# Rotated q and k, added and turned by TensorE in PSUM

## The chip, the cores and the metric

The kernel runs on all 8 cores of one Trainium2 chip. Each core computes one of 8 batch elements and no core waits for another. The time is the device time of the slowest core in microseconds, the median over several executions; below it are the compute engines of a core: TensorE (PE in the rows, PEld its weight loads), VectorE (DVE), ScalarE (ACT), GpSimd (POOL). Each works through its own instructions in order, and semaphores tie them together.

## What is computed

The reference is a small network of two layers, each an attention and a feed-forward block. The change lies in the attention of the second layer, on 512 tokens of width 128 with 16 heads of 64:

```python
qkv = jnp.einsum('btc,oc->bto', x, wqkv)
q, k, v = jnp.split(qkv, 3, axis=-1)
q, k, v = (to_heads(q), to_heads(k), to_heads(v))
q = _rmsnorm(q, q_norm_w)      # x / sqrt(mean(x^2) + 1e-6) * w
k = _rmsnorm(k, k_norm_w)
q = _rope(q, cos, sin)         # [x1 cos - x2 sin, x1 sin + x2 cos]
k = _rope(k, cos, sin)
attn = jnp.einsum('bhtd,bhsd->bhts', q, k) * scale
attn = jnp.where(causal, attn, -jnp.inf)
attn = jax.nn.softmax(attn.astype(jnp.float32), axis=-1)
out = jnp.einsum('bhts,bhsd->bhtd', attn, v)
```

## The kernel before

The second attention goes through 8 rounds. A round r is one half of the tokens (256, as two blocks of 128 on the partitions; rounds 0 to 3 the first half, 4 to 7 the second) and four heads. Each round has three projected tiles of 128 x 512 f32 in PSUM: queries (kind or a = 0), keys (1) and values (2). Five pieces of work on successive rounds overlap in a software pipeline written out by hand: loops over a step s on every engine do, for instance on TensorE, the scores of round s, the row maxima's scores of round s + 1, turns of rounds s + 1 and s + 2, and projections of round s + 3. In the first steps (the fill, from about 104 us) there is little to overlap.

The way of one query or key tile before the change:

- TensorE projects it (`project`, six matmuls of 256 columns) into PSUM bank 6 (the first rounds use others too).
- ScalarE copies it to SBUF (`copy_tile`, L637, into `qraw[a]`) and squares it (`square_tile`, L644). VectorE sums the squares by head (`sum_squares`, L1603), ScalarE makes the inverse root of each sum (`root_unit`, L650 and L654, into `rinv`).
- The cosine part, the tile times a table: of the queries by VectorE, read from PSUM (`cosines`, L1594), of the keys by GpSimd from `qraw` (`key_cosines`, L460). Both go into `rot1[a]`.
- The sine part by GpSimd, in two halves since the halves of a head change places (`sine_part`, L453 and L454, into `rot2[a]`).
- GpSimd adds the two (`rotate`, L469) and multiplies by the inverse root (L474) into `zn`, of which there are two, by the round's parity.
- TensorE turns the tile: four 128 x 128 f32 transposes into PSUM bank 7 (`turn_part`, L1079). ScalarE writes its high part in bf16 (`high_part`, L659), VectorE the remainder (`low_part`, L1609).

The rest of a round: `rows1` gives scores for the row maxima, which VectorE takes (`unit_max`, L1627); `turn_max1` (L1142) turns the maxima and ScalarE negates them (L672); `columns` gives the scores the other way round in two score tiles (four in rounds 4 to 7), of which ScalarE takes the exponential twice (`exponents`, L682 and L683) and VectorE the low part of the weights (`low_weights`, L1634); `values1` multiplies by the values, and VectorE divides (`attention_rows`, L1642 and L1643).

The order of ScalarE at the place that matters: the exponentials of the first score tile of the next round, then `copy_tile` and `square_tile` of the query tile two rounds further on, then the exponentials of the second score tile, a high part, then the square and the copy of the key tile. The order of VectorE: `low_weights` of the first score tile, `cosines`, a maximum. Matmuls go through one helper, so all have line L783; the value projection may start only when the key tile has been copied out of bank 6.

## Time and profile before

| | us |
|---|---|
| median of 3 runs | 302.76 |
| their range | 301.27 to 303.37 |
| the profiled execution | 302.14 |
| its span, on the slowest core (core 3) | 300.3 |
| spans of the 8 cores | 297.0 to 300.3 |

| engine, share of the span busy | us | instructions |
|---|---|---|
| PE | 251.1 (84%) | 2831 |
| DVE | 203.7 (68%) | 485 |
| ACT | 177.3 (59%) | 334 |
| POOL | 170.9 (57%) | 156 |

The busy shares are means over stages with different limits; the part that the diff touches goes from about 104 to 192 us. A busy time of TensorE contains modelled ends: several matmuls in a row overlap, and what a group costs is read from its start to the start of what follows. The granted clock is given as a share of 2.4 GHz.

### The profile page before, as it was taken

Reading aid. Unit: us, or ns where it says so; the run is one execution under the profiler, and the core shown is the slowest. Engines: PE = TensorE matmul, PEld = TensorE weight load, DVE = VectorE, ACT = ScalarE, POOL = GpSimd, SP = SyncE. Lnnn points to the kernel's source line nnn. Section 1 sums busy time; section 2 is a strip of 40 time slices with the busy share of each in tenths; the row PEclk is TensorE's granted clock in tenths of the full one; section 3 lists DMA queues with packets and bytes.
Section 4 is the critical chain, followed back from the end, with each engine's and each line's share of the span. In section 5 each row is a group of like instructions: output and inputs, shape, how many; then the busy total and the mean of one; then the engine's idle time right before and its main releaser. Section 6 shows DMA issues by size and latency. Waiting matters only on the chain. (4 is left out here: it accounts for less than half of the span.)

```text
span 300.3 us, 7157 instructions; the slowest of 8 cores (297.0 to 300.3 us)
## 1 busy us (share of the span) xinstructions
PE 251.1 (84%) x2831; PEld 184.6 (61%) x2831; DVE 203.7 (68%) x485; ACT 177.3 (59%) x334; POOL 170.9 (57%) x156
## 2 busy tenths in 40 slices
PE   6899873999788755877978877979899999999982
PEld 2355552666335243656756654759798787999981
DVE  5466382427677763889996899755966984668553
ACT  3458924355323374888974796765837568666660
POOL 2244069970000089999999849586702754656662
PEclk9799997799999996999995999999999999999998
DMA  5999842017000000000000001556300000000000
GB/s 146 256 174 172 215 146 72 2 25 118 0 0 2 0 1 3 0 2 0 3 2 0 2 2 54 169 179 173 134 2 3 0 2 3 2 0 3 20 0 19
DMA packets 7489, 15.84 MB, mean 53 GB/s; under 512 B 2048, under 2 KB 4256, under 8 KB 7200
## 3 DMA queue, kind: packets, MB, share of 16 engines
q1 hardware_dynamic: 6320, 10.95, 12.4%
q0 software_dynamic: 432, 3.93, 8.1%
q10 hardware_dynamic: 704, 0.50, 0.7%
q8 instruction: 22, 0.36, 0.5%
q14 instruction: 11, 0.09, 0.1%
HBM read 19.05 MB, written 0.26 MB: 64 GB/s over the span
## 5 line engine op out<-in xcount | busy, mean ns | idle before, releaser
L783 PE MATMUL ps<-region 64*128 64x256 bf16 (+7 forms) x524 | 55.3, 268 | 9.9 <-DVE mxw L1627 5.8
L496 POOL TENSOR_TENSOR region<-stage,region 128x512 bf16<-128x512 f32 x32 | 37.2, 1165 | 36.2 <-ACT region L759 36.0
L783 PE MATMUL ps<-masks_b,ident_b 128*128 128x128 bf16 (+2 forms) x258 | 46.9, 289 | 5.1 <-DVE mv L1354 2.6
L783 PE MATMUL ps<-xh,gu_b 128*128 128x256 bf16 x384 | 48.1, 273 | 0.8 <-DVE stage L1831 0.6
L783 PEld LDWEIGHTS ps<-region 64*128 64x128 bf16 (+3 forms) x524 | 30.4, 98 | 23.7 <-DVE mxw L1627 8.0
L783 PEld LDWEIGHTS ps<-xh,gu_b 128*128 128x128 bf16 x384 | 35.9, 98 | 5.9 <-DVE stage L1831 2.4
L1831 DVE TENSOR_TENSOR stage<-region,ps 128x256 f32<-128x256 f32 x64 | 26.4, 418 | 19.5 <-ACT region L765 18.6
L783 PEld LDWEIGHTS ps<-masks_b,ident_b 128*128 128x128 bf16 x258 | 20.2, 100 | 25.5 <-issue 11.3
L765 ACT ACTIVATE region<-ps 128x256 f32<-128x256 f32 x64 | 24.2, 385 | 16.6 <-PE ps L783 16.2
L1428 DVE TENSOR_REDUCE mxb<-ps 128x2 bf16<-128x512 f32 (+1 forms) x28 | 18.3, 686 | 17.2 <-PE ps L783 16.9
L1627 DVE TENSOR_REDUCE mxw<-ps 128x2 bf16<-128x512 f32 (+3 forms) x32 | 25.7, 825 | 5.3 <-PE ps L783 5.1
L783 PE MATMUL ps<-down_b,region 128*128 128x128 bf16 x384 | 26.5, 219 | 1.6 <-POOL region L496 1.6
L453 POOL TENSOR_TENSOR stage<-gu_b,csq 128x256 f32<-128x256 f32 x16 | 11.6, 724 | 25.8 <-ACT gu_b L637 25.8
L783 PEld LDWEIGHTS ps<-down_b,region 128*128 128x128 bf16 x384 | 23.8, 98 | 2.9 <-POOL region L496 2.2
L783 PE MATMUL ps<-wqkv_b,xh 128*128 128x256 bf16 x144 | 21.3, 290 | 3.1 <-DVE gu_b L1594 1.7
L759 ACT CAST region<-stage 128x512 bf16<-128x512 f32 x32 | 19.7, 615 | 5.3 <-DVE stage L1831 5.1
L682 ACT ACTIVATE region<-ps 128x768 bf16<-128x768 f32 (+1 forms) x18 | 15.9, 884 | 10.3 <-PE ps L783 10.2
L683 ACT ACTIVATE ps<-ps 128x768 f32<-128x768 f32 (+1 forms) x24 | 21.3, 887 | 0.0
L469 POOL TENSOR_TENSOR gu_b<-gu_b,stage 128x512 f32<-128x512 f32 x16 | 20.3, 1266 | 1.8
L1634 DVE TENSOR_TENSOR region<-ps,region 128x768 bf16<-128x768 f32 (+1 forms) x18 | 18.7, 1039 | 3.5 <-ACT ps L683 3.4
L474 POOL TENSOR_TENSOR gu_b<-gu_b,rinv 128x512 f32<-128x512 f32 x16 | 16.7, 1042 | 5.9 <-issue 4.7
L1079 PE MATMUL ps<-c_ident_f,gu_b 128*128 128x128 f32 x64 | 11.4, 307 | 8.2 <-POOL gu_b L474 8.2
(221 smaller groups left out, 505.5 us busy)
## 6 DMA issues: line engine op xcount, KB each, us to landing
gu_b<-in_gu POOLq DMA_DIRECT2D x1, 2048.0 KB, 23.7
first_w<-in_gu SPq DMA_DIRECT2D x4, 512.0 KB, 3.6
stage<-in_gu SPq DMA_DIRECT2D x4, 512.0 KB, 3.9
stage<-in_wqkv SPq DMA_DIRECT2D x2, 512.0 KB, 14.3
first_w<-in_down SPq DMA_DIRECT2D x2, 512.0 KB, 4.1
stage<-in_down SPq DMA_DIRECT2D x2, 512.0 KB, 3.8
down_b<-in_down POOLq DMA_DIRECT2D x1, 1024.0 KB, 9.4
wqkv_b<-in_wqkv POOLq DMA_DIRECT2D x1, 768.0 KB, 11.6
```

Source lines behind the costliest of these rows:

```text
L469: pool.tensor_tensor(rot1[a], rot1[a], rot2[a], ALU.add).then_inc(b_z, 1)
L474: pool.tensor_tensor(zn[p % 2][a].rearrange("p (k d) -> p k d", d=HD1), rot1[a].rearrange("p (k d) -> p k d", d=HD1), rinv[:, a, :].unsque ...
L496: pool.tensor_tensor(h1[:, m % 4, 1, :], h1f[:, m % 4, :], h1[:, m % 4, 0, :], ALU.subtract)\
L682: act.activation(dst, src, ACT.Exp, scale=SCALE1).then_inc(e1, 1)
L683: act.activation(src, src, ACT.Exp, scale=SCALE1).then_inc(e1, 1)
L759: act.copy(h1[:, n % 4, 0, :], h1f[:, n % 4, :]).then_inc(h1_hi, 1)
L765: act.activation(gact[:, k % RING, :], ps[:, k % RING, 0:256], ACT.Gelu).then_inc(gelu_done, 1)
L783: return pe.matmul(o, l, r, start=start, stop=stop, skip_group_check=True)
L1428: dve.tensor_reduce(mxb[:, g, qb, 2 * half:2 * half + nh], bank(n % 2).rearrange("p (h n) -> p h n", h=nh), X, ALU.max).then_inc(mx0_done, 1)
L1627: last = dve.tensor_reduce(dst[:, :, 0:1], ps[:, 4:6, col:col + (qb + 1) * P], X, ALU.max)
L1634: dve.tensor_tensor(q[:, 1], ps[:, slot1(i):slot1(i) + 2, 0:w], q[:, 0], ALU.subtract).then_inc(lo1, 1)
L1831: dve.tensor_tensor(h1f[:, n % 4, 256 * part:256 * part + 256], gact[:, k % RING, :], ps[:, k % RING, 256:512], ALU.mult).then_inc(h1_read ...
```

## The change

GpSimd no longer adds cosine and sine part. Instead it first multiplies `qraw[a]` in place by the inverse root (`normalise_tile`), and both parts are formed of the scaled tile. TensorE's turn reads both: for each of the four 128 x 128 blocks two f32 matmuls with the identity as the moving operand, accumulated in PSUM, take the place of one transpose. There are now two `rot1` and two `rot2` of each kind, by the round's parity; `zn` is gone. The cosines of the queries read the scaled tile in SBUF instead of PSUM, and VectorE makes them one round later in its order. GpSimd does all work on a round's key tile in the step after that of its query tile. A bank of PSUM is free for the next projection once it is squared, no longer only after the cosines.

```diff
-        rot1 = [gu_lo[:, 1024 + 512 * a:1536 + 512 * a] for a in range(2)]
-        zn = [[gu_lo[:, 2048 + 1024 * r + 512 * a:2560 + 1024 * r + 512 * a] for a in range(2)] for r in range(2)]
-        rot2 = [stage[:, 0, 512 * a:512 * a + 512] for a in range(2)]
+        rot1 = [[gu_lo[:, 2048 + 1024 * r + 512 * a:2560 + 1024 * r + 512 * a] for a in range(2)] for r in range(2)]
+        rot2 = [[b[:, 512 * a:512 * a + 512] for a in range(2)] for b in (stage[:, 0, :], gu_lo[:, 1024:2048])]
...
+            def normalise_tile(r, a):
+
+                pool.wait_ge(b_copied, 2 * r + a + 1)
+                pool.wait_ge(b_rinv, 2 * r + a + 1)
+                q = qraw[a].rearrange("p (k d) -> p k d", d=HD1)
+                pool.tensor_tensor(q, q, rinv[:, a, :].unsqueeze(2).to_broadcast([P, 2 * T, HD1]), ALU.mult).then_inc(b_qn, 1)
...
-            def rotate(p, a):
-
-                n = 2 * p + a
-                pool.wait_ge(b_t2, n + 1)
-                pool.wait_ge((b_t1, b_tk)[a], p + 1)
-                pool.tensor_tensor(rot1[a], rot1[a], rot2[a], ALU.add).then_inc(b_z, 1)
...
             for s in range(-FILL, ROUNDS - 2):
                 rest, new = round_at(s, 2), round_at(s, 3)
-                for p in rest:
-                    rotate(p, 1)
-                for p in new:
-                    sine_part(p, 0)
-                    rotate(p, 0)
-                    sine_part(p, 1)
-                    key_cosines(p)
+                for r in rest:
+                    normalise_tile(r, 1)
+                    sine_part(r, 1)
+                    key_cosines(r)
+                for r in new:
+                    normalise_tile(r, 0)
+                    sine_part(r, 0)
...
                 act.wait_ge(pj, 3 * p + a + 1)
-                if p:
-                    act.wait_ge((b_t2, b_tk)[a], p if a else n - 1)
+                if p and a:
+                    act.wait_ge(b_tk, p)
+                elif p:
+                    act.wait_ge(b_t2, n - 1)
+                    act.wait_ge(b_t1, p)
                 act.copy(qraw[a], bank(tile_bank(p, a))).then_inc(b_copied, 1)
...
                 elif kind == 1:
-                    pe.wait_ge(b_t1, r + 1)
+                    pe.wait_ge(b_sq, 2 * r + 1)
...
-                        col = (HT * x + t) * P
-                        last = pe.transpose(ps[:, 7, col:col + P], zn[r % 2][a][:, 256 * t + P * x:256 * t + P * x + P],
-                                            ident_f)
+                        o, block = ps[:, 7, (HT * x + t) * P:(HT * x + t + 1) * P], slice(256 * t + P * x, 256 * t + P * x + P)
+                        mm(o, rot1[r % 2][a][:, block], ident_f, stop=False)
+                        last = mm(o, rot2[r % 2][a][:, block], ident_f, start=False)
...
             def cosines(r):
-                dve.wait_ge(b_copied, 2 * r + 1)
-                dve.wait_ge(b_sq, 2 * r + 1)
-                if r:
-                    dve.wait_ge(b_zn, 2 * r - 1)
-                dve.tensor_tensor(heads_of(rot1[0]), heads_of(bank(tile_bank(r, 0))),
+                dve.wait_ge(b_qn, 2 * r + 1)
+                if r >= 2:
+                    dve.wait_ge(b_tr, 2 * r - 3)
+                dve.tensor_tensor(heads_of(rot1[r % 2][0]), heads_of(qraw[0]),
...
-                for r in ahead:
+                for r in new:
                     cosines(r)
```

On GpSimd, one round in the middle (`gu_b` holds `qraw`, `rot1`, `zn` and one `rot2`, `stage` the other `rot2`, `csq` the tables), before:

```order
L453 TENSOR_TENSOR stage<-gu_b,csq 128x8x32
L454 TENSOR_TENSOR stage<-gu_b,csq 128x8x32
L469 TENSOR_TENSOR gu_b<-gu_b,stage 128x512
L474 TENSOR_TENSOR gu_b<-gu_b,rinv 128x512
L453 TENSOR_TENSOR stage<-gu_b,csq 128x8x32
L454 TENSOR_TENSOR stage<-gu_b,csq 128x8x32
L460 TENSOR_TENSOR gu_b<-gu_b,csq 128x512
L469 TENSOR_TENSOR gu_b<-gu_b,stage 128x512
L474 TENSOR_TENSOR gu_b<-gu_b,rinv 128x512
```

and after:

```order
L448 TENSOR_TENSOR gu_b<-gu_b,rinv 128x512
L461 TENSOR_TENSOR stage<-gu_b,csq 128x8x32
L462 TENSOR_TENSOR stage<-gu_b,csq 128x8x32
L466 TENSOR_TENSOR gu_b<-gu_b,csq 128x512
L448 TENSOR_TENSOR gu_b<-gu_b,rinv 128x512
L461 TENSOR_TENSOR gu_b<-gu_b,csq 128x8x32
L462 TENSOR_TENSOR gu_b<-gu_b,csq 128x8x32
```

Nine instructions became seven, and the scaling stands first. On ScalarE, from the exponentials of a first score tile to the copy of the key tile (the words in brackets are the semaphores waited for: `sc1` the scores, `pj` the projection, `b_t2` the sine part, `b_t1` the cosines of the queries), before:

```order
L682 ACTIVATE region<-ps 128x768 [waits sc1]
L683 ACTIVATE ps<-ps 128x2x384
L637 COPY gu_b<-ps 128x512 [waits b_t2,pj]
L644 ACTIVATE first_w<-ps 128x512 [waits b_red,pj]
L682 ACTIVATE region<-ps 128x768 [waits sc1]
L683 ACTIVATE ps<-ps 128x2x384
L659 CAST region<-ps 128x2x256 [waits b_tr]
L644 ACTIVATE first_w<-ps 128x512 [waits b_red,pj]
L637 COPY gu_b<-ps 128x512 [waits b_tk,pj]
```

and after:

```order
L677 ACTIVATE region<-ps 128x768 [waits sc1]
L678 ACTIVATE ps<-ps 128x2x384
L632 COPY gu_b<-ps 128x512 [waits b_t1,b_t2,pj]
L639 ACTIVATE first_w<-ps 128x512 [waits b_red,pj]
L677 ACTIVATE region<-ps 128x768 [waits sc1]
```

The order is the same; the first copy has one wait more. On VectorE the cosines keep their place behind `low_weights` of the same tile, but read SBUF, and are those of the round before:

```order
L1629 TENSOR_TENSOR region<-ps,region 128x768
L1589 TENSOR_TENSOR gu_b<-gu_b,csq 128x512
L1622 TENSOR_REDUCE mxw<-ps 128x2 x2
L1598 TENSOR_REDUCE ve<-first_w 128x8
L1604 TENSOR_TENSOR region<-ps,region 128x2x256
```

Before, the second of these rows read `gu_b<-ps,csq`, that is PSUM.

## Rows read from the trace of the kernel before

**Rows 1.** Busy time by stretch: length, then engines (instructions), clock, DMA share, GB/s

```profile
104.00:124.85 20.85, 13.09 (x96) 9.06 (x96) 12.03 (x20) 12.35 (x31) 18.04 (x20) 0.84 0.01 2
124.85:133.80 8.95, 6.77 (x88) 5.02 (x86) 7.86 (x13) 7.83 (x17) 8.57 (x10) 1.00 0.00 0
133.80:143.32 9.52, 7.90 (x124) 6.20 (x122) 7.57 (x14) 8.39 (x18) 9.09 (x10) 1.00 0.01 2
143.32:152.28 8.96, 7.91 (x124) 6.20 (x124) 8.38 (x17) 7.88 (x17) 8.59 (x9) 1.00 0.01 3
152.28:165.85 13.57, 10.74 (x120) 7.98 (x118) 10.57 (x16) 8.20 (x17) 13.08 (x14) 0.75 0.01 1
165.85:179.46 13.61, 10.70 (x158) 7.93 (x156) 12.72 (x18) 11.19 (x20) 7.86 (x10) 1.00 0.01 2
179.46:191.82 12.36, 10.07 (x187) 7.68 (x185) 11.46 (x16) 9.06 (x14) 10.12 (x7) 1.00 0.28 87
```

**Rows 2.** GpSimd's groups, 106 to 183 us: busy us, mean ns | idle before

```profile
L469 POOL TENSOR_TENSOR gu_b<-gu_b,stage 128x512 f32<-128x512 f32 x16 | 20.3, 1266 | 1.8
L474 POOL TENSOR_TENSOR gu_b<-gu_b,rinv 128x512 f32<-128x512 f32 x16 | 16.7, 1042 | 5.9 <-issue 4.7
L453 POOL TENSOR_TENSOR stage<-gu_b,csq 128x256 f32<-128x256 f32 x16 | 11.6, 724 | 25.8 <-ACT gu_b L637 25.8
L460 POOL TENSOR_TENSOR gu_b<-gu_b,csq 128x512 f32<-128x512 f32 x8 | 10.2, 1270 | 0.0
```

**Rows 3.** TensorE's waits before turns (total, times, longest): 104-191 us, then 122-148

```profile
PE ps L1079 <- POOL gu_b L474: 8.2, 6, 3.1
...
PE ps L1079 <- POOL gu_b L474: 2.9, 3, 1.0
```

**Rows 4.** TensorE's timeline near 199 us: start, us, form, count

```profile
198.47 1.16 PE L783 MATMUL ps<-c_wo,region 128*128 128x128 f32 x8
199.46 0.60 PE L1185 MATMUL ps<-c_ident_f,region 128*128 128x128 f32 x4
199.99 0.39 PE L783 MATMUL ps<-region 64*128 64x512 bf16 x2
```

**Rows 5.** Timeline of one plain round, TensorE, ScalarE, VectorE

```profile
144.50 0.83 PE L783 MATMUL ps<-wqkv_b,xh 128*128 128x256 bf16 x6
...
144.97 0.81 ACT L683 ACTIVATE ps<-ps 128x768 f32<-128x768 f32 x1
...
145.17 0.39 PE L783 MATMUL ps<-masks_b,ident_b 128*128 128x128 bf16 x4
...
145.70 0.59 ACT L637 COPY gu_b<-ps 128x512 f32<-128x512 f32 x1
...
145.89 0.95 DVE L1634 TENSOR_TENSOR region<-ps,region 128x768 bf16<-128x768 f32 x1
...
146.87 0.69 DVE L1594 TENSOR_TENSOR gu_b<-ps,csq 128x512 f32<-128x512 f32 x1
...
148.08 0.62 ACT L659 CAST region<-ps 128x512 bf16<-128x512 f32 x1
...
149.04 0.63 ACT L637 COPY gu_b<-ps 128x512 f32<-128x512 f32 x1
...
149.72 0.83 PE L783 MATMUL ps<-wqkv_b,xh 128*128 128x256 bf16 x6 [0.22 <-ACT gu_b L637]
...
150.92 0.66 PE L1079 MATMUL ps<-c_ident_f,gu_b 128*128 128x128 f32 x4 [0.37 <-POOL gu_b L474]
```

**Rows 6.** TensorE's first two turns, in the fill

```profile
109.98 0.66 PE L1079 MATMUL ps<-c_ident_f,gu_b 128*128 128x128 f32 x4 [1.86 <-POOL gu_b L474]
...
115.09 1.12 PE L1079 MATMUL ps<-c_ident_f,gu_b 128*128 128x128 f32 x4 [3.15 <-POOL gu_b L474]
```

**Rows 7.** Timeline: VectorE's product of SBUF operands, and TensorE's wait at 186.76

```profile
103.07 0.69 DVE L1391 TENSOR_TENSOR x<-x,means 128x512 f32<-128x512 f32 x1
...
186.76 0.34 PE L783 MATMUL ps<-region 64*128 64x384 bf16 x2 [0.88 <-DVE mxw L1627]
```

More of the change, by code:

```diff
@@ L246, in build @@
             mixT_ps mixT_ready y_ps h_ps h_ready h0_hi h0_lo
-            pj b_copied b_sq b_t1 b_tk b_t2 b_red b_ln b_rinv b_z b_zn b_tr b_hi b_lo
+            pj b_copied b_sq b_t1 b_tk b_t2 b_red b_ln b_rinv b_qn b_tr b_hi b_lo
             v1_hi v1_lo v1_ones sr1 mx1_done nm_ps nm_ready sc1 e1 lo1 pv1
@@ L258, in build @@
          mix_ready, mixT_ps, mixT_ready, y_ps, h_ps, h_ready, h0_hi, h0_lo,
-         pj, b_copied, b_sq, b_t1, b_tk, b_t2, b_red, b_ln, b_rinv, b_z, b_zn, b_tr, b_hi, b_lo,
+         pj, b_copied, b_sq, b_t1, b_tk, b_t2, b_red, b_ln, b_rinv, b_qn, b_tr, b_hi, b_lo,
          v1_hi, v1_lo, v1_ones, sr1, mx1_done, nm_ps, nm_ready, sc1, e1, lo1, pv1,
@@ L442, in heads_of, with sine_part @@
                 return a.rearrange("p (t h d) -> p t h d", t=HT, h=4)
-            def sine_part(p, a):
-                n, mid = 2 * p + a, HD1 // 2
-                src, dst = heads_of(qraw[a]), heads_of(rot2[a])
+            def normalise_tile(r, a):
[3 more added lines that the diff above has]
+                pool.tensor_tensor(q, q, rinv[:, a, :].unsqueeze(2).to_broadcast([P, 2 * T, HD1]), ALU.mult).then_inc(b_qn, 1)
+            def sine_part(r, a):
+                n, mid = 2 * r + a, HD1 // 2
+                src, dst = heads_of(qraw[a]), heads_of(rot2[r % 2][a])
                 def sines(lo, hi):
-                    return csq[:, a, 1, half(p // QUADS), lo:hi].unsqueeze(2).to_broadcast([P, HT, 4, hi - lo])
-                pool.wait_ge(b_copied, n + 1)
+                    return csq[:, a, 1, half(r // QUADS), lo:hi].unsqueeze(2).to_broadcast([P, HT, 4, hi - lo])
+                pool.wait_ge(b_qn, n + 1)
+                if n >= 4:
+                    pool.wait_ge(b_tr, n - 3)
                 pool.tensor_tensor(dst[:, :, :, 0:mid], src[:, :, :, mid:HD1], sines(0, mid), ALU.mult)
@@ L456, in key_cosines @@
             def key_cosines(r):
-                if r:
-                    pool.wait_ge(b_zn, 2 * r)
-                pool.tensor_tensor(heads_of(rot1[1]), heads_of(qraw[1]),
+                pool.tensor_tensor(heads_of(rot1[r % 2][1]), heads_of(qraw[1]),
                                    csq[:, 1, 0, half(r // QUADS)].unsqueeze(2).to_broadcast([P, HT, 4, HD1]), ALU.mult)\
                     .then_inc(b_tk, 1)
-            def rotate(p, a):
-                n = 2 * p + a
-                pool.wait_ge(b_t2, n + 1)
-                pool.wait_ge((b_t1, b_tk)[a], p + 1)
-                pool.tensor_tensor(rot1[a], rot1[a], rot2[a], ALU.add).then_inc(b_z, 1)
-                pool.wait_ge(b_z, n + 1)
-                pool.wait_ge(b_rinv, n + 1)
-                if n >= 4:
-                    pool.wait_ge(b_tr, n - 3)
-                pool.tensor_tensor(zn[p % 2][a].rearrange("p (k d) -> p k d", d=HD1),
-                                   rot1[a].rearrange("p (k d) -> p k d", d=HD1),
-                                   rinv[:, a, :].unsqueeze(2).to_broadcast([P, 2 * T, HD1]), ALU.mult).then_inc(b_zn, 1)
             for s in range(-FILL, ROUNDS - 2):
                 rest, new = round_at(s, 2), round_at(s, 3)
-                for p in rest:
-                    rotate(p, 1)
-                for p in new:
-                    sine_part(p, 0)
-                    rotate(p, 0)
-                    sine_part(p, 1)
-                    key_cosines(p)
+                for r in rest:
[5 more added lines that the diff above has]
+                    sine_part(r, 0)
             for k in range(QKV_CHUNKS, CHUNKS):
@@ L652, in root_unit @@
                 if n >= 2:
-                    act.wait_ge(b_zn, n - 1)
+                    act.wait_ge(b_qn, n - 1)
                 act.activation(rinv[:, a, :], ve1[:, a, :], ACT.Exp, scale=-0.5).then_inc(b_rinv, 1)
@@ L1051, in project @@
                     if r:
-                        pe.wait_ge((b_t1, b_copied, v1_lo)[kind], (r, 2 * r, r)[kind])
+                        pe.wait_ge((b_sq, b_copied, v1_lo)[kind], (2 * r - 1, 2 * r, r)[kind])
                 elif kind == 0:
-                    pe.wait_ge(b_t1 if r == FILL else v1_lo, r)
+                    pe.wait_ge(*((b_sq, 2 * r - 1) if r == FILL else (v1_lo, r)))
                 elif kind == 1:
-                    pe.wait_ge(b_t1, r + 1)
+                    pe.wait_ge(b_sq, 2 * r + 1)
                 else:
@@ L1072, in turn_part @@
                 n = 2 * r + a
-                pe.wait_ge(b_zn, n + 1)
+                pe.wait_ge(b_t2, n + 1)
+                pe.wait_ge((b_t1, b_tk)[a], r + 1)
                 if n:
```

1 line of the change is left out of this document (removed).

## The prediction, made before the change was run

> **What bounds the kernel now.** I read five views, in this order. The busy times per stretch, cut where TensorE starts the first score matmuls of a round [rows 1]: the stage that the diff touches runs from 104 to 191.8 us. VectorE, ScalarE, GpSimd and TensorE are all well loaded there; in the three plain rounds from 124.85 to 152.28 GpSimd is the fullest, 8.57 of 8.95 us, 9.09 of 9.52 and 8.59 of 8.96. The GpSimd groups [rows 2] say why: per round two sine parts (two halves of 0.72 each), two adds (1.27), two scalings (1.04) and one key cosine (1.27), that is 4 x 0.72 + 2 x 1.27 + 2 x 1.04 + 1.27 = 8.8 us, which is the length of a plain round. The waits [rows 3]: TensorE stands 8.2 us before its turns for the scaled tile that GpSimd makes. So GpSimd sets the pace up to about 172 us. But the second engine is near: in the timeline of one round [rows 5] the key turn at 150.92 waited only 0.37 us for GpSimd, so without GpSimd that round would still last about 8.6 us; the three plain-round turns that wait do so for 2.9 us together. Freeing GpSimd altogether is worth 0.4 to 1 us a round.
>
> **What the change does, and what each part costs.**
>
> *GpSimd.* The two adds go: 2 x 1.27 = 2.5 us a round, 8.8 becomes 6.3. It stops being the bound. The rest of its work keeps its rows' lengths.
>
> *TensorE.* Each turn of a tile was 4 transposes and becomes 8 f32 matmuls (two per 128x128 block, cosine and sine part, accumulated). The price of both stands in [rows 4]. Four transposes: 199.46 to the next work at 199.99, 0.5 us. Four f32 matmuls of the same 128x128x128 shape in the code are 8 records (f32 is issued as two) and fill 198.47 to 199.46, 0.99 us. So a turn goes from 0.5 to 1.98 us, +1.5 us, at the full clock (2.4 GHz); 16 turns are +24 us of TensorE time. That the added matmuls take the place of 16 adds of 1.27 us on another engine does not make them cheap.
>
> The Trainium skill, "FP8 and Floating Point Precision", TensorE Precision Notes, says that true FP32 takes four passes through the array. From that, an estimate is 4 x 128 columns at 2.4 GHz, 0.213 us a matmul, which would make a turn 1.7 us; the trace's 0.248 us decides. The rule speaks against the change, since a transpose costs 0.12 here.
>
> *ScalarE and VectorE, by the new waits.* In the code before, the copy of the next round's query tile out of PSUM (L637) waits for a sine part that is long done, and the cosines on VectorE read PSUM beside it. After, that copy also waits for the cosines of the round before, since they now read the same SBUF tile. And VectorE has these cosines behind the low part of the first weights (L1634), which itself waits for both exponentials of ScalarE just ahead of the copy. So the copy can no longer follow the exponentials: in [rows 5] the exponentials end at 144.97 + 0.81 = 145.78, L1634 takes 145.89 to 146.84, the cosines 146.87 to 147.56 (0.69 is also what an f32 product of two SBUF operands takes on VectorE [rows 7]), and the copy starts at 147.60 instead of 145.70. ScalarE is in order, so everything behind it moves by 1.9 us: the square, the second exponentials, the high part, the key tile's square and its copy (149.04, now 150.94).
>
> *One plain round walked through.* The value projection waits for that key copy: 149.72 becomes 151.62. It fills 0.66 us (the same six matmuls, 144.50 to 145.17), so the turn of the key tile starts at 152.28. From the turn to the next round's scores there are 152.28 - 150.92 = 1.36 us now, of which 0.5 is the turn; after 0.86 + 1.98 = 2.84. Next scores: 152.28 + 2.84 = 155.12. The round that began at 143.32 takes 11.8 us in place of 8.96, **+2.85**. TensorE's own sum says nearly the same: 7.91 busy plus 3.0 is 10.9, plus about one wait. The other turn, of the query tile, now has to await the cosines (147.6) and ends 149.55, just ahead of the high part of ScalarE, which the copy has moved from 148.08 to 149.98; it costs nothing more. GpSimd's 6.3 us fit inside.
>
> *The sum*, by the stretches of [rows 1]:
> - 124.85 to 133.80 and 133.80 to 143.32: the first has no value matmuls yet (11.8 - 0.5 = 11.25 against 8.95), the second does (11.8 against 9.52): +2.3 and +2.3.
> - 143.32 to 152.28: +2.85.
> - 152.28 to 165.85: four row maxima on VectorE now lie between TensorE's score matmuls, and I let them cover 0.4 of the query turn's 1.5; the key turn has no cover: +1.1 + 1.5 = +2.6. But the granted clock averages 0.75 there, that is 1.2 GHz for half of the 13.57 us, after TensorE had waited; if TensorE, with more to do, keeps 2.4 GHz, about 2 come back. I take +0.5; with the clock down as before, and the key turn at half speed as well, it would be +4.
> - 165.85 to 179.46: the low weights ahead of the cosines are a third wider here (1024 columns against 768), so the copy, and with it the second exponentials, comes 1.9 + 0.95 / 4 = 2.1 us later: +2.1. The turns lie beside that.
> - 179.46 to 191.82: no tile is copied any more. The query turn meets an idle 0.88 us at 186.76 [rows 7], so +0.6; the last key turn has no cover, +1.5; VectorE does cosines one round later than before, +0.3: +2.4.
> - 104 to 124.85, the fill: tiles are now scaled first, so the first turn comes 0.5 to 1 us later than 109.98 [rows 6]. The key tiles then come earlier than before, since GpSimd has less queued: the wait of 3.15 us at 115.09 mostly closes. Each of three turns on the path adds 1.5 at the full clock and 3 at half (0.84 is granted on average here). Bounds -0.5 and +5; I take +2.1.
>
> Together 2.1 + 2.3 + 2.3 + 2.85 + 0.5 + 2.1 + 2.4 = **14.5 us**. Nothing behind 192 us changes: the splits of the weights on GpSimd have the same two conditions. The profiled execution took 302.14 us (span 300.3), so it becomes 316.7; the median of the runs is 302.76, 0.6 above, so I say **317 us**.
>
> **Rivals.**
> - *The forecast*: TensorE at +3 us a round and the copy behind the cosines are both on the path. For it: both chains give almost the same length, so neither hides by the other being wrong. 0.62; its own range 311 to 322.
> - *Only TensorE's time counts*, because VectorE finds the low part and cosines earlier than my walk or the waits overlap: a plain round is 7.9 + 3.0 less the 0.5 to 1 us of GpSimd wait that it fills, about 10.3, so +1.2 each, and about half of the rest: +8, 310 us. 0.18.
> - *The clock drops* in the fill and again near 160 us, where each f32 turn takes 4 us in place of 2: +5 and +4 in place of +2.1 and +0.5, 323 us. 0.10. Against it: TensorE idles less.
> - *VectorE and GpSimd disturb each other*: the cosines read two SBUF operands where before one was PSUM. No row here has such a pair beside GpSimd; between nothing and the whole 0.69 us once more per round on the path, 8 x 0.69 = +5.5, 322 us. 0.04. The Trainium skill, "GPSIMD Engine Reference", Key points, states that the two engines share SBUF interfaces when VectorE reads two SBUF inputs; that is this mechanism.
> - *Not slower*: TensorE absorbs the 24 us. Over the stage it is busy 67.2 of 87.8 us [rows 1], so 20.6 are idle, and GpSimd's 20 us of adds vanish from the engine that sets the pace. It decides if the idle time lies where the turns are. If the copy costs nothing, the clock stays up and the turns fill every gap, rounds run at VectorE's 8.4 to 9 us: 298 to 303 us. 0.06. Against it: the waits before turns are 8.2 us in all, and only 2.9 of them from 122 to 148 us [rows 3].
>
> **How the numbers follow.** About one per cent (3 us) is what a measurement of this kernel can tell from no change. Faster by over 1% (below 299.7) only with the last rival at its best, 0.03. Within 1%, the rest of it, 0.04. Slower, 0.93. The range takes the first three cases apart from their ends: 308 to 323.
>
> **What would show it.** After: GpSimd busy about 20 us less, with waits before the first scaling; records of the f32 turn four times as many (256 in place of 64), 24 us more of TensorE; plain rounds of 11 to 12 us; the copy of the query tile preceded by idle time that ends with the cosines on VectorE, about 1.8 us a round. I am wrong on the copy if ScalarE shows no such idle time, on the matmuls if 8 of them fill much less than 2 us, and on the whole if the rounds stay near 9 us. If the granted clock near 160 us stays down, my term there is too small.

## The result, and the profile after

Slower, by about what was forecast. Median 319.52 us (318.28 to 319.88) against 302.63 us of the kernel before on the same chip (301.27 to 303.37): ratio 1.0556, 95% interval 1.0509 to 1.0603, +16.9 us where 14.5 were forecast. The profiled execution took 319.69 us (span 317.9, core 7), the one of before 302.14 (span 300.3).

Busy times by engine, from the page of the changed kernel:

```profile
PE 269.5 (85%) x3023; PEld 206.7 (65%) x3023; DVE 204.6 (64%) x485; ACT 177.8 (56%) x334; POOL 153.4 (48%) x140
```

TensorE has 192 records more (4 x 64 - 64: the f32 turns) and 18.4 us more work, where 24 were forecast; GpSimd has 16 instructions and 17.5 us less, where its 16 adds had been 20.3: some of its other products take longer now, the key cosines 1.38 us on average in place of 1.27. VectorE and ScalarE have what they had (203.7 and 177.3 us before). The stretches that answer to [rows 1], cut at the same place of each round (length, then TensorE, its weight loads, VectorE, ScalarE, GpSimd, then granted clock, DMA share, GB/s):

```profile
104.00:128.29 24.29, 19.00 (x148) 15.41 (x148) 12.96 (x22) 13.04 (x32) 14.28 (x16) 0.93 0.01 1
128.29:139.44 11.15, 9.14 (x113) 7.99 (x112) 8.22 (x13) 7.93 (x17) 7.45 (x9) 1.00 0.01 1
139.44:151.03 11.59, 10.25 (x148) 9.15 (x148) 7.83 (x14) 8.48 (x18) 6.86 (x8) 1.00 0.00 1
151.03:163.30 12.27, 10.28 (x150) 9.17 (x148) 9.17 (x17) 7.97 (x17) 6.13 (x7) 1.00 0.01 2
163.30:179.11 15.81, 12.48 (x144) 9.90 (x143) 11.09 (x16) 8.04 (x16) 6.13 (x7) 0.89 0.01 2
179.11:194.42 15.31, 13.27 (x181) 10.73 (x180) 13.24 (x18) 11.75 (x21) 6.13 (x7) 1.00 0.00 1
194.42:209.88 15.46, 12.80 (x212) 10.57 (x210) 12.07 (x17) 8.88 (x14) 12.07 (x8) 1.00 0.30 83
```

The first stretch holds 1.28 us that are not the change's: TensorE begins the first projection of the stage at 105.42 us, before at 104.14, behind work that the diff leaves as it was. Without them the fill is 2.16 us longer. The others: +2.20, +2.07, +3.31, +2.24, +1.70, +3.10. Together 16.8; with the 1.28 ahead and 0.5 that is made good behind the stage, the span's 17.6.

GpSimd's groups from 106 to 200 us, which answer to [rows 2], and the waits from 104 to 200 us (total, times, longest), to [rows 3]:

```profile
L448 POOL TENSOR_TENSOR gu_b<-gu_b,rinv 128x512 f32<-128x512 f32 x16 | 16.7, 1042 | 66.3 <-ACT rinv L649 66.3
L466 POOL TENSOR_TENSOR gu_b<-gu_b,csq 128x512 f32<-128x512 f32 x8 | 11.0, 1380 | 0.0
```

```profile
POOL gu_b L448 <- ACT rinv L649: 66.3, 13, 28.6
ACT gu_b L632 <- DVE gu_b L1589: 12.8, 6, 2.5
ACT region L654 <- PE ps L778: 11.9, 10, 2.6
DVE region L1604 <- ACT region L654: 10.8, 9, 2.5
```

The adds are gone and GpSimd waits. The new wait stands in the second line of the waits: ScalarE's copy waits for the cosines, 12.8 us in six rounds. The third and fourth lines are ScalarE waiting for a turned tile, and VectorE waiting for ScalarE's high part of it. Before, over the same 104 to 200 us, they read:

```profile
ACT region L659 <- PE ps L1079: 11.5, 12, 2.1
DVE region L1609 <- ACT region L659: 3.3, 3, 2.0
```

So ScalarE's wait for turned tiles is not new, but VectorE's wait behind it has grown from 3.3 to 10.8 us.

The timeline of one plain round, which answers to [rows 5] (TensorE, ScalarE, VectorE, GpSimd):

```profile
155.93 0.46 PE L778 MATMUL ps<-c_ident_f,gu_b 128*128 128x128 f32 x2 [1.40 <-issue]
156.23 0.39 PE L778 MATMUL ps<-c_ident_f,stage 128*128 128x128 f32 x2
156.45 0.39 PE L778 MATMUL ps<-c_ident_f,gu_b 128*128 128x128 f32 x2
...
157.79 0.82 PE L778 MATMUL ps<-wqkv_b,xh 128*128 128x256 bf16 x6
...
159.97 0.83 PE L778 MATMUL ps<-wqkv_b,xh 128*128 128x256 bf16 x6 [0.59 <-ACT gu_b L632]
160.64 0.39 PE L778 MATMUL ps<-c_ident_f,gu_b 128*128 128x128 f32 x2
...
162.42 0.72 PE L778 MATMUL ps<-vmem,region 128*128 128x65 bf16 x18
```

```profile
152.67 0.81 ACT L678 ACTIVATE ps<-ps 128x768 f32<-128x768 f32 x1
155.94 0.59 ACT L632 COPY gu_b<-ps 128x512 f32<-128x512 f32 x1 [2.46 <-DVE gu_b L1589]
...
158.81 0.63 ACT L639 ACTIVATE first_w<-ps 128x512 f32<-128x512 f32 x1
159.29 0.62 ACT L632 COPY gu_b<-ps 128x512 f32<-128x512 f32 x1
```

```profile
153.60 0.95 DVE L1629 TENSOR_TENSOR region<-ps,region 128x768 bf16<-128x768 f32 x1
154.46 1.37 DVE L1589 TENSOR_TENSOR gu_b<-gu_b,csq 128x512 f32<-128x512 f32 x1
```

```profile
154.01 1.26 POOL L466 TENSOR_TENSOR gu_b<-gu_b,csq 128x512 f32<-128x512 f32 x1
```

The chain by way of the copy is the one that the prediction walked: the exponentials end at 153.48, the low part and the cosines follow, the copy starts when the cosines end, and the value projection waits for the key tile's copy. Three lengths differ. A turn fills 1.78 us (160.64 to 162.42), not 1.98. The cosines took 1.37 us, not 0.69, with GpSimd's key cosines beside them. And TensorE stands 1.40 us before the query turn, until the cosines end, with the key projection (157.79) queued behind that turn. (The trace puts this wait down to "issue"; it ends at 155.93, 0.1 us after the cosines, which ran from 154.46 to 155.83.)

### The profile page after: what moved, and what is told of

Read it like the earlier page. It is cut to its first block and busy times, and to the rows that moved or that the text cites. A ratio compares the mean times of both kernels' runs of the same rounds, so it can differ in the third digit from the quotient of the medians.

```text
span 317.9 us, 7519 instructions; the slowest of 8 cores (315.4 to 317.9 us)
## 1 busy us (share of the span) xinstructions
PE 269.5 (85%) x3023; PEld 206.7 (65%) x3023; DVE 204.6 (64%) x485; ACT 177.8 (56%) x334; POOL 153.4 (48%) x140
## 3 DMA queue, kind: packets, MB, share of 16 engines
q1 hardware_dynamic: 6320, 10.95, 12.1%
## 5 line engine op out<-in xcount | busy, mean ns | idle before, releaser
L778 PE MATMUL ps<-region 64*128 64x256 bf16 (+7 forms) x524 | 54.6, 265 | 10.5 <-DVE mxw L1622 6.3
L778 PE MATMUL ps<-masks_b,ident_b 128*128 128x128 bf16 (+2 forms) x258 | 47.7, 294 | 3.4 <-DVE mv L1350 1.9
L448 POOL TENSOR_TENSOR gu_b<-gu_b,rinv 128x512 f32<-128x512 f32 x16 | 16.7, 1042 | 66.3 <-ACT rinv L649 66.3
L778 PE MATMUL ps<-c_ident_f,gu_b 128*128 128x128 f32 x192 | 30.4, 290 | 6.9 <-POOL stage L462 4.6
L778 PEld LDWEIGHTS ps<-c_ident_f,gu_b 128*128 128x128 f32 x192 | 26.0, 201 | 8.3 <-POOL stage L462 5.1
L778 PE MATMUL ps<-wqkv_b,xh 128*128 128x256 bf16 x144 | 20.0, 280 | 2.5 <-ACT gu_b L632 2.3
L654 ACT CAST region<-ps 128x512 bf16<-128x512 f32 x16 | 9.5, 592 | 17.3 <-PE ps L778 17.3
```

What stands on the lines that cost most here:

```text
L448: pool.tensor_tensor(q, q, rinv[:, a, :].unsqueeze(2).to_broadcast([P, 2 * T, HD1]), ALU.mult).then_inc(b_qn, 1)
L654: act.copy(qk1[:, 2 * quad:2 * quad + 2, a, 0, HS * c:HS * c + HS], bank(7).rearrange("p (g s) -> p g s", g=2)).then_inc(b_hi, 1)
L778: return pe.matmul(o, l, r, start=start, stop=stop, skip_group_check=True)
```

## The experiments

The rounds of each profiled execution, from the first score matmul of a round to the next, beside the medians (the kernel before ran beside each on the same chip: 303.26, 303.63 and 303.33 us for runs 1 to 4, 5 to 8 and 9 to 12):

| run | median us | ratio, 95% interval | three plain rounds, us | three later rounds |
|---|---|---|---|---|
| before | 302.63 | 1 | 8.96, 9.51, 8.96 | 13.57, 13.61, 12.36 |
| after | 319.52 | 1.0509 to 1.0603 | 11.15, 11.59, 12.27 | 15.81, 15.31, 15.46 |
| 1 turns by transposes | 309.95 | 1.0178 to 1.0267 | 10.84, 11.26, 10.23 | 14.62, 14.13, 14.44 |
| 2 two query tiles | 319.30 | 1.0460 to 1.0561 | 10.95, 11.40, 12.07 | 15.95, 15.08, 16.98 |
| 3 both | 303.57 | 0.9989 to 1.0022 | 8.12, 8.52, 8.65 | 13.40, 13.73, 15.16 |
| 4 before, eight matmuls | 312.74 | 1.0283 to 1.0343 | 9.90, 10.45, 10.48 | 15.41, 15.00, 14.88 |
| 5 cosines first | 317.34 | 1.0410 to 1.0487 | 10.47, 10.91, 11.04 | 15.49, 15.09, 15.55 |
| 6 short key cosines | 320.35 | 1.0512 to 1.0572 | 11.15, 11.58, 11.57 | 13.84, 15.22, 18.52 |
| 7 key tile added on GpSimd | 313.47 | 1.0301 to 1.0354 | 9.70, 10.10, 10.23 | 15.15, 15.13, 14.33 |
| 8 before, no add | 297.83 | 0.9770 to 0.9828 | 7.75, 8.31, 8.36 | 13.62, 13.60, 12.36 |
| 9 first half transposed | 314.43 | 1.0326 to 1.0408 | 10.51, 11.13, 11.80 | 14.89, 14.85, 14.45 |
| 10 runs 7 + 2 + 5 | 308.15 | 1.0117 to 1.0245 | 8.70, 9.11, 9.35 | 14.05, 15.13, 14.35 |
| 11 run 10 + run 9's turn | 305.26 | 1.0040 to 1.0075 | 8.21, 8.61, 8.85 | 11.99, 14.64, 15.45 |
| 12 run 11, projection first | 308.92 | 1.0119 to 1.0209 | 8.34, 9.00, 8.85 | 14.79, 16.68, 13.84 |

The medians of the kernel before differ by up to 0.3% between these groups. What a run saves against the changed kernel is therefore taken below from the ratios: 1.0556 less its own, times 303 us. The intervals reach 0.2 to 0.6% to either side, 0.5 to 2 us, so a difference of that size between two runs is not told from nothing. The rounds come from one execution each, on its slowest core. Runs 1, 3, 4, 6 and 8 don't compute the reference: 1, 3 and 8 leave the sine part out of q and k, 4 reads one tile twice and so doubles them, 6 leaves most of the key cosines as they were. They only price a piece of the work.

### Runs 1 to 3: the turn, the wait, and both

Run 1 puts four transposes of the cosine part in place of the eight matmuls, and leaves the sine part out:

```diff
-                        mm(o, rot1[r % 2][a][:, block], ident_f, stop=False)
-                        last = mm(o, rot2[r % 2][a][:, block], ident_f, start=False)
+                        last = pe.transpose(o, rot1[r % 2][a][:, block], ident_f)
```

> The changed kernel with four transposes of the cosine part per turn in place of eight f32 matmuls; the sine part is left out of q and k. All waits, also that of the copy for the cosines, stay. Forecast theory (key turn on the path, query turn beside ScalarE's stall): each key turn gives back 1.5 us, the query turns give something only in the fill and in rounds 4 to 7: 12 to 14 us less than the changed kernel, about 306.5 us, plain rounds near 10.8. Rival 'only TensorE's time counts': 20 to 24 us less, 296 to 300 us. Rival 'the copy behind the cosines sets the round alone': within 3 us of the changed kernel, 317 to 319 us.

Run 2 keeps the matmuls and gives the query tile a second buffer, so that the copy waits for cosines one round older. The copy's part of the edit:

```diff
-                elif p:
-                    act.wait_ge(b_t2, n - 1)
-                    act.wait_ge(b_t1, p)
-                act.copy(qraw[a], bank(tile_bank(p, a))).then_inc(b_copied, 1)
+                elif p >= 2:
+                    act.wait_ge(b_t2, n - 3)
+                    act.wait_ge(b_t1, p - 1)
+                act.copy(raw(p, a), bank(tile_bank(p, a))).then_inc(b_copied, 1)
```

> The changed kernel with a second SBUF tile for the raw queries, by the round's parity, so that the copy no longer waits for the cosines of the round before; the eight matmuls stay. Forecast theory (both chains equally long, so taking one away gives little): 1 to 4 us less than the changed kernel, 315.5 to 318.5 us, plain rounds 11.5 to 12. Rival 'the copy's wait is the cause, TensorE has room': 10 us less or more, at most 309 us. Rival 'TensorE alone': no difference, 319 us.

Run 3 does both, and so leaves the sine part out too:

> Both at once: second query tile and four transposes (sine part left out). Forecast theory: the two together take away more than the sum of each alone; plain rounds at 8.6 to 9.2 us, bound by VectorE; total 298 to 303 us. If a third cause were at work (GpSimd and VectorE disturbing each other, the later cosines), rounds stay at 9.8 us or more and the total at 306 us or more.

Measured: 309.95, 319.30 and 303.57 us, ratios 1.0222, 1.0511 and 1.0006. The short turns alone save 10.1 us, the wait alone 1.4 (its interval overlaps that of the changed kernel), and both together 16.7, where the two alone add to 11.5. Two removals that bring more together than their sum point to two chains of nearly equal length side by side; that the short turns save so much alone is because the key turn lies behind both of them, between the key tile's copy and the next scores. The timeline of run 2 shows the second one, again in the third plain round, which starts at 149.80:

```profile
152.17 0.59 ACT L636 COPY norm<-ps 128x512 f32<-128x512 f32 x1
...
156.76 0.59 ACT L658 CAST region<-ps 128x512 bf16<-128x512 f32 x1 [2.10 <-PE ps L782]
...
157.91 0.58 ACT L636 COPY gu_b<-ps 128x512 f32<-128x512 f32 x1
```

```profile
154.70 0.46 PE L782 MATMUL ps<-c_ident_f,gu_b 128*128 128x128 f32 x2 [1.41 <-issue]
158.55 0.83 PE L782 MATMUL ps<-wqkv_b,xh 128*128 128x256 bf16 x6 [0.39 <-ACT gu_b L636]
```

The query tile's copy now follows the exponentials at once (152.17), and still the key tile's copy comes 8.11 us after the round's start (157.91 - 149.80), where it came 8.26 us after it in the changed kernel (159.29 - 151.03). What holds it is the query turn: it waits for the cosines (153.23 to 154.60), then fills 1.86 us, and ScalarE waits 2.10 us for the turned tile; the key projection is queued behind the turn. So both the copy and the turn hang on the late cosines. In run 3 the same distance is 6.04 us (147.74 - 141.70), near the 5.72 of before (149.04 - 143.32):

```profile
147.74 0.58 ACT L636 COPY gu_b<-ps 128x512 f32<-128x512 f32 x1
```

Runs 1 to 3 all missed what was expected, by a little: run 1 was to come to about 306.5 and kept 3.4 us more, run 2 came out 0.8 us above its range and run 3 0.6. In the profiled core of run 1 (core 5) the two first plain rounds had a granted clock of 0.89 and 0.95. Core 0 of the same execution had the full clock in all three and took 9.71, 10.10 and 10.22 us. Run 3, with the wait gone too, took 8.12, 8.52 and 8.65: once the turns are short, the wait costs 1.6 us a round. Core 5's first plain round, then core 0's third:

```profile
125.11:135.95 10.84, 7.70 (x88) 5.99 (x87) 8.30 (x13) 8.15 (x18) 7.75 (x10) 0.89 0.01 2
...
143.59:153.81 10.22, 7.70 (x126) 6.37 (x124) 8.48 (x17) 7.86 (x17) 6.53 (x8) 1.00 0.01 2
```

### Runs 4 and 8: each side of the trade alone, in the kernel before

Run 4 is the kernel before, its turns made of eight matmuls; run 8 is the kernel before without GpSimd's adds.

```diff
-                        last = pe.transpose(ps[:, 7, col:col + P], zn[r % 2][a][:, 256 * t + P * x:256 * t + P * x + P],
-                                            ident_f)
+                        mm(o, zn[r % 2][a][:, block], ident_f, stop=False)
+                        last = mm(o, zn[r % 2][a][:, block], ident_f, start=False)
```

> The kernel before with eight f32 matmuls per turn: both read the finished tile, so that q and k come out doubled. GpSimd's work and all waits are those of before. Walking its plain round: the query turn pushes the key projection by about 1, the key turn adds 1.5 less the 0.4 wait for GpSimd: +2.0 to 2.4 a round, 314 to 318 us in all, nearly the whole loss of the change. Rival 'the copy behind the cosines is the main cause': +8 us or less, under 311 us.

```diff
-                pool.tensor_tensor(rot1[a], rot1[a], rot2[a], ALU.add).then_inc(b_z, 1)
-                pool.wait_ge(b_z, n + 1)
```

> The kernel before without GpSimd's adds of cosine and sine part (the sine part is left out); nothing else moves. It shows what the relief of GpSimd by 2.5 us a round is worth alone. Forecast theory: plain rounds go from 8.96 to about 8.6, the first turns come 1.3 us earlier, 3 to 5 us less in all, 298 to 300 us. If GpSimd were the only bound: 2 us or more in each plain round and 12 us or more in all.

Measured: 312.74 and 297.83 us, ratios 1.0313 and 0.9799, +9.5 and -6.1 us. Run 4 came out 1.3 us under its range, between that range and the rival's "under 311 us", and so supports neither; run 8 came out 0.2 under its own. What GpSimd is spared (20 us of work) is worth 6.1 us; what TensorE gets (16 turns of 1.29 us more, 20.6 us of work) costs 9.5. The trade by itself is thus about +3.4, if the two add up. The rest comes with the new order, in which the cosines follow the scaling and read the copied tile, and two runs price it alone: run 8 and run 1 both turn by four transposes, without adds and without the sine part, one in the old order and one in the new. Their ratios are 0.0423 apart, 12.8 us. So the +16.9 are made up, to 0.1 us, of -6.1 (the adds gone, run 8), +12.8 (the new order, from run 8 to run 1) and +10.1 (the dear turns, from run 1 to the changed kernel): most of the loss is the order's.

This also says how far run 3 goes. It is level with the kernel before, but it has no adds either, so its measure is run 8: it stays 6.3 us above it (ratios 1.0006 and 0.9799). Its plain rounds are only 0.2 to 0.4 us longer than run 8's; the largest piece is the last stretch, 15.16 us against 12.36, at a granted clock of 0.77. Two cores of run 3 had the full clock there, and core 3 took 13.10: some 2 of the 2.8 us are the clock's. Removing the wait and the dear turns does not, then, take away the whole cost of the change, and what is left of it was not followed further. Run 8's third plain round shows what is left when GpSimd no longer sets the pace: VectorE has 8.28 us of its 8.36.

```profile
140.23:148.59 8.36, 7.71 (x124) 6.26 (x123) 8.28 (x17) 7.77 (x17) 6.05 (x8) 1.00 0.01 3
```

### Runs 5 and 6: when the cosines run, and what runs beside them

Run 5 puts the cosines ahead of the low part of the first weights on VectorE:

```diff
+                for r in new:
+                    cosines(r)
                 for r in rows:
                     low_weights(r, 0)
...
-                for r in new:
-                    cosines(r)
```

> The changed kernel with one change in VectorE's order: the cosines ahead of the low weights of the first score tile in place of behind them; all arithmetic is the same. The copy then waits for 0.7 to 1.4 us of cosines, not for 0.95 of low weights as well. If the copy's wait is on the path together with the turns: about 0.9 us less in each plain round (10.3 to 10.7 in place of 11.2 and 11.6), 4 to 6 us in all, 314 to 316 us. If TensorE's time alone sets the round: no difference (319 to 320 us).

Run 6 shortens GpSimd's key cosines to 4 of 64 columns a head from the third tile on:

```diff
+                w = HD1 if r < 2 else 4
-                pool.tensor_tensor(heads_of(rot1[r % 2][1]), heads_of(qraw[1]),
+                pool.tensor_tensor(heads_of(rot1[r % 2][1])[:, :, :, 0:w], heads_of(qraw[1])[:, :, :, 0:w],
...
```

> The changed kernel with GpSimd's key cosines cut to 4 of 64 columns from round 2 on, so that GpSimd is idle when VectorE makes its cosines; the other key cosines are stale. If the two disturb each other through SBUF (VectorE's cosines took 0.68 to 1.37 us in the changed kernel, longest beside the key cosines): all cosines of rounds 2 to 7 back at 0.68 to 0.76 us, and 1 to 2.5 us less in all, 317 to 318.5 us. If their length has another cause: as in the changed kernel, 319.5 us.

Run 5 measured 317.34 us (ratio 1.0449, 3.2 us saved), 1.3 above its range. The copy's wait is thus on the path even with the long turns, though for less than was expected. Its plain rounds are shorter by 0.7, 0.7 and 1.2 us, and ScalarE's wait fell from 12.8 to 7.9 us, not to nothing:

```profile
153.08 0.59 ACT L632 COPY gu_b<-ps 128x512 f32<-128x512 f32 x1 [1.24 <-DVE gu_b L1589]
```

Ahead of the cosines on VectorE stand two row maxima, and the cosines themselves (151.96) took 1.01 us. Run 6 measured 320.35 (1.0542), 1.9 above its range: no gain that can be told, so what the disturbance costs in the whole time stays open. That it stretches the cosines is in the trace. In the three rounds in which GpSimd was idle beside them they took 0.68 us, where the changed kernel had 1.37, 1.17 and 0.76, and the third plain round is 0.7 us shorter (11.57). In the two before (0.94 and 0.83 us) GpSimd's sine part still ran beside them; at 195 us they run beside a split of the down weights instead, and both are stretched. VectorE's row, then GpSimd's:

```profile
153.74 0.68 DVE L1590 TENSOR_TENSOR gu_b<-gu_b,csq 128x512 f32<-128x512 f32 x1
...
195.20 1.81 DVE L1590 TENSOR_TENSOR gu_b<-gu_b,csq 128x512 f32<-128x512 f32 x1
```

```profile
194.34 2.12 POOL L368 TENSOR_TENSOR down_b<-first_w,down_b 128x1024 bf16<-128x1024 f32 x1
196.42 2.57 POOL L368 TENSOR_TENSOR down_b<-stage,down_b 128x1024 bf16<-128x1024 f32 x1
```

Its last round had a clock of 0.82 and took 18.52 us, 3 more than in the changed kernel, which is where the gain went in that execution; why the clock fell there was not tried.

### Run 7: only the key tile goes back to GpSimd

GpSimd adds the key tile's two parts behind its cosines, and TensorE turns that tile by four transposes; the query tile keeps eight matmuls.

```diff
                     key_cosines(r)
+                    add_key(r)
...
+                        if a:
+                            last = pe.transpose(o, rot1[r % 2][a][:, block], ident_f)
+                            continue
```

> Half of the change undone: the key tile gets its add on GpSimd and its four transposes back (results unchanged), the query tile keeps eight matmuls. GpSimd has 7.5 us a round. Forecast theory (the key turn is on the path, the query turn lies beside ScalarE's stall): nearly all that four transposes everywhere gave, 9 to 12 us less than the changed kernel, 308 to 310.5 us. If both turns count alike: half of it, 314 to 315 us.

Measured 313.47 us (1.0328, 6.9 us saved), 3.0 above its range. The key turn is shorter by 1.3 us in every round, and the plain rounds by 1.4, 1.5 and 2.0; but the wait for the cosines stays (13.3 us in all), and the query turn with it. The 6.9 us are two thirds of the 10.1 that short turns of both kinds saved, though GpSimd has the key adds again: the theory, by which the query turn costs nothing and nearly all should have come back, does not hold, and neither does "both turns count alike".

### Run 9: one matmul of each pair as a transpose

```diff
-                        mm(o, rot1[r % 2][a][:, block], ident_f, stop=False)
+                        pe.transpose(o, rot1[r % 2][a][:, block], ident_f)
                         last = mm(o, rot2[r % 2][a][:, block], ident_f, start=False)
```

> The changed kernel, with one instruction of each pair in every turn replaced: the cosine part is transposed into PSUM and only the sine part is added by a matmul with the identity (four transposes and four matmuls in a turn instead of eight matmuls). By the rows of before and after a transpose takes about 0.13 us and a matmul 0.22 to 0.25, so a turn should fall from 1.79 to 1.4 us. TensorE's pass and ScalarE's late copy stay equally long chains: if the turn's own time counts as in the run with transposes alone (9.6 us for 1.3 us per turn less), 0.4 us per turn gives 3 us, 316 to 317. If a matmul that adds to what a transpose has left in PSUM costs something of its own (a wait between the two kinds), a turn stays at 1.8 us and the time at 319.5.

Measured 314.43 us (1.0367, 5.7 us saved), 1.6 below the 316 expected. A matmul may add to what a transpose left in PSUM, at no cost between the two: each block takes 0.11 + 0.22 us (core 6, a query turn, first two blocks and last):

```profile
152.26 0.30 PE L1075 MATMUL ps<-c_ident_f,gu_b 128*128 128x128 f32 x1 [1.40 <-issue]
152.40 0.39 PE L778 MATMUL ps<-c_ident_f,stage 128*128 128x128 f32 x2
152.63 0.27 PE L1075 MATMUL ps<-c_ident_f,gu_b 128*128 128x128 f32 x1
152.74 0.39 PE L778 MATMUL ps<-c_ident_f,stage 128*128 128x128 f32 x2
...
153.40 0.39 PE L778 MATMUL ps<-c_ident_f,stage 128*128 128x128 f32 x2
153.62 0.82 PE L778 MATMUL ps<-wqkv_b,xh 128*128 128x256 bf16 x6
```

The query turn fills 1.36 us (152.26 to 153.62) in place of 1.86 (155.93 to 157.79). Sixteen turns x 0.5 = 8 us, of which 5.7 show in the time; each round is 0.5 to 1.0 us shorter. The first half microsecond off each turn thus pays by some 70%, all 1.3 of run 1 by half (10.1 of 20.6 us).

### Runs 10 to 12: can the changed kernel be saved?

Run 10 joins the edits of runs 7, 2 and 5; run 11 adds run 9's turn for the query tile; run 12 moves the key projection ahead of the query turn on TensorE, and the key tile's square and copy ahead of the high part on ScalarE. Its edit on TensorE:

```diff
-                for r in turn:
-                    turn_part(r, 0)
                 for r in new:
                     project(r, 1)
+                for r in turn:
+                    turn_part(r, 0)
```

> The changed kernel with three edits at once: the key tile's add is back on GpSimd with its four transposes, the query tile has a second buffer in turns, and VectorE multiplies by the cosines ahead of the low half of the weights. Per plain round TensorE has some 9.0 us of work (9.75 less 1.3 minus the late waits), GpSimd 7.5 us. If both chains have to be cut together, as the run with transposes and a second tile said, this should come out well below the 313.5 of the key add alone: 305 to 308. If the second tile is worth nothing beside eight matmuls in the query turn, and cosines ahead are worth the 2.2 us seen alone: 311.

> The run e10_key_add_two_tiles_early, with the query turn too made of four transposes and four matmuls that add. 0.4 us less per query turn, eight turns, six of them in the stage's rounds: 1.5 to 3 us below that run if TensorE's pass is the longer chain there, nothing if ScalarE's or GpSimd's is.

> The run e11_key_add_two_tiles_mixed, with TensorE projecting the next key tile ahead of the query turn, and ScalarE squaring and copying that key tile ahead of the high half of the turned query. The projection fills the time in which TensorE waits for the query's parts (1 to 2.5 us per round in the changed kernel), and GpSimd gets the key tile 1.5 us earlier. If a wait is left ahead of the query turn in the run before this, 1 us per round goes, 4 to 6 us in all, 298 to 303. If none is left, the change of order does nothing or costs, since the query's high half and then its low half come later on ScalarE and VectorE and the row scores wait for them: 0 to +3 us.

Measured: 308.15, 305.26 and 308.92 us. Run 10 came out 0.2 us above its range; it saves 11.4 us, and as runs 5 and 7 alone add to 10.1, that leaves little for the second tile. Run 11 was to be 1.5 to 3 us below run 10 and is 2.9 below it by the medians, 3.7 by the ratios; it saves 15.1. In run 11 no wait is left before either turn of the third plain round, nor before ScalarE's two copies; the three plain rounds are together 1.8 us shorter than before's:

```profile
143.33:152.18 8.85, 8.42 (x132) 7.31 (x130) 8.48 (x17) 7.95 (x17) 7.82 (x9) 1.00 0.01 3
...
178.81:194.26 15.45, 12.61 (x196) 9.82 (x194) 12.21 (x17) 8.97 (x14) 12.05 (x10) 0.89 0.23 71
```

TensorE has 8.42, VectorE 8.48 of 8.85 us: balanced, and full. Its fourth stretch is shorter too, at full clock (11.99 against 13.57 at 0.75). Against this it loses 1.7 us in the fill, 1.0 in the fifth stretch (14.64 against 13.61) and most in the last, 15.45 us against 12.36, at a clock of 0.89. So the median is 0.6% above before (interval 1.0040 to 1.0075). Run 12 was to win 4 to 6 us if a wait was left and to cost 0 to 3 if none was; none was, and it costs 3.2 by the ratios (3.7 by the medians), just above its range: turned tile, high part and low part all come later, and VectorE stands 14.5 us for ScalarE's high part in place of 7.3 (waits of run 12, then of run 11).

```profile
DVE region L1620 <- ACT region L664: 14.5, 9, 5.5
```

```profile
DVE region L1620 <- ACT region L664: 7.3, 6, 2.8
```

No version that computes the reference beats the kernel before. Run 8 is faster, but leaves out the sum. Run 3, which is level with it, leaves it out too.

## Why the prediction was right, and where it wasn't

**The bound and the two mechanisms: right.** GpSimd's relief, the price of the turns and the copy behind the cosines are all in the trace. "Both chains give almost the same length" is what runs 1 to 3 show for the stretch up to the key tile's copy. The rival in which only TensorE's time counts would have had run 1 bring back everything, down to run 8's time; 12.8 us stayed above that, and 6.7 above the kernel before.

**The turn: mis-sized.** "a turn goes from 0.5 to 1.98 us, +1.5" measured 1.78 to 1.79, +1.3. The piece of [rows 4] held only four matmuls, and the first of a row can cost more: behind a wait 0.30 us where the next take 0.22 (155.93 to 156.23, then 156.45), but 0.22 straight behind a projection (160.64 to 160.86). No wait stood ahead of [rows 4], so why its four took 0.99 us is not shown. The estimate of 0.213 us a matmul from the Trainium skill, "FP8 and Floating Point Precision", TensorE Precision Notes, is nearer to the 0.223 of a turn in mid-stream than the 0.248 that I took. Some ten turns stand in the sum at their full price, so about 2 us of the 14.5 are too dear by this; that the terms below still come out so near, or too small, is partly luck, as waits that I had left out fill the place.

**"It costs nothing more", of the query turn: wrong.** I had it end just ahead of ScalarE's high part and left it at that. The key projection is queued behind it on TensorE, and the square and copy of the key tile behind that on ScalarE. This is the second of the two equal chains in run 2, and the reason why taking the copy's wait away was worth nothing. The sum hardly suffered in the plain rounds, since the other chain has the same length there: the number was luck at this step. Run 7 shows the same from the other side, as a third of what short turns save stays with the query turn.

**The copy: right in kind, its size off in one round of three.** 1.9 us were foreseen; the plain rounds have 1.95, 1.84 and 2.46, the last because the cosines took 1.37 us. That was the rival of 4%: VectorE and GpSimd disturb each other. It is real, and costs up to 0.7 us in this kernel where the two meet, not in every round: the eight cosines took 0.69, 0.68, 0.93, 0.83, 1.37, 1.17, 0.76 and 0.76 us, 1.7 us above 8 x 0.69 together, where 5.5 was the rival's bound. What of it reaches the whole time run 6 could not tell. With it the third plain round came to 12.27 where the walk said 11.8.

**Plain rounds:** +2.20, +2.07 and +3.31 against 2.3, 2.3 and 2.85. **165.85 to 179.46:** +1.70 against 2.1. **Fill:** +2.16 against 2.1. The clock was not lower as a whole, 0.93 on average against 0.84 before; its slow part changed places. The first turn came after a wait of 3.77 us, at half clock, and filled 3.4 us (112.33 to 115.77), where before it had the full clock; the second had the full clock, where before it ran at half.

```profile
112.33 0.65 PE L778 MATMUL ps<-c_ident_f,gu_b 128*128 128x128 f32 x2 [3.77 <-POOL stage L462]
...
115.77 1.56 PE L778 MATMUL ps<-wqkv_b,xh 128*128 128x256 bf16 x12
```

**152.28 to 165.85: wrong.** "if TensorE, with more to do, keeps 2.4 GHz, about 2 come back. I take +0.5" measured +2.24. Cores that had the full clock in this round show the two parts of it. Core 2 of the kernel before, then core 0 of the changed kernel:

```profile
152.26:163.57 11.31, 8.25 (x120) 6.23 (x118) 10.48 (x16) 7.78 (x16) 10.83 (x12) 1.00 0.01 1
...
162.37:176.70 14.33, 10.94 (x144) 8.98 (x144) 10.99 (x16) 8.03 (x16) 6.13 (x7) 1.00 0.01 2
```

At the full clock the change costs 3.0 us here, where +2.6 were written. The clock costs 2.3 us on the profiled core before (13.57 at 0.75) and still 1.5 after (15.81 at 0.89), so 0.8 came back and not 2. TensorE, with more to do, did not keep 2.4 GHz on that core: it stood without a matmul from 167.00 to 169.00, and from 171.00 to 173.00 it had 1.2 GHz.

**179.46 to 191.82: too small,** +3.10 against 2.4. I had left out that VectorE would wait for the turned query tile. Before, its low part ran at 186.61 with no wait; after, ScalarE's high part comes later than VectorE is free:

```profile
203.48 0.69 DVE L1604 TENSOR_TENSOR region<-ps,region 128x512 bf16<-128x512 f32 x1 [1.16 <-ACT region L654]
```

VectorE has 12.07 of 15.46 us of work there and had 11.46 of 12.36: in the stretch where it was all but full, added waits can hardly be hidden. The terms missed by +0.1, -0.1, -0.2, +0.5, +1.7, -0.4 and +0.7 us in the order of the stretches: 2.2 together, and the fifth is most of it.

## What to carry to other kernels

Moving an add into PSUM is not free because the matmul "was there anyway": a f32 transpose and a f32 matmul of the same block cost 0.11 to 0.13 and 0.22 us here, so a transposed sum of two costs TensorE about four times the transpose, and one as transpose plus an adding matmul about three times. (The Trainium skill, "Perfetto Trace Analysis", Transposes, asks that a logical transpose use the transpose and not a standard matmul; these rows are its price for f32.) Before such a trade, ask which instruction each new operand comes from and what is queued behind its consumers: here one late product of 0.7 to 1.4 us held back both a copy on ScalarE and a projection on TensorE. And where removing a wait brings next to nothing, try it together with the other suspect before dropping it: 1.4 and 10.1 us became 16.7. Price the new order by itself as well, as from run 8 to run 1: it cost more than the dear turns.

## What the runs showed of the hardware

- A product of two SBUF operands on VectorE (128x512, f32) takes 0.68 us alone, up to 1.37 in the changed kernel beside GpSimd's product of 1.27 us and 1.78 in run 12, where it started 0.03 us behind that product (170.03 and 170.00), and 1.81 beside GpSimd's splits (run 6); with one operand in PSUM it took 0.68 to 0.69 in all eight rounds of the kernel before, although GpSimd was at work for 8.6 of 9 us there, and GpSimd's products beside it kept their 0.72 and 1.27 us. In the rows of these runs the one that starts second is the one stretched: GpSimd's key cosines took 1.71 us where VectorE had started 0.24 us ahead of them (142.98 and 142.74), 1.26 where VectorE came later. The Trainium skill, "GPSIMD Engine Reference", Key points, says that VectorE and GpSimd share SBUF interfaces and meet there when VectorE has two SBUF inputs; the trace agrees, and the sizes are these.
- A f32 matmul with start=False may add to a bank part that a transpose has filled, and TensorE goes from one to the other without a gap (run 9).
- TensorE's wait for VectorE's cosines is shown as "issue" in the rows; only the neighbouring rows tell what ended it.
